# Layer 1's q and k stacks with 64 rows in each half, in a four-layer cross-attention kernel

### What is the reference?

```python
q = hidden_state @ Wq + bq
k = encoder_hidden_state @ Wk + bk
v = encoder_hidden_state @ Wv + bv
q = q.reshape(b, l, KVH, GROUPS, HD).transpose(0, 2, 3, 1, 4)
...
scores = jnp.einsum('bkgld,bksd->bkgls', q, k) * scale
scores = scores + encoder_attention_mask[:, :, None, :, :]
attn = jax.nn.softmax(scores, axis=-1)
out = jnp.einsum('bkgls,bksd->bkgld', attn, v)
out = out.transpose(0, 3, 1, 2, 4).reshape(b, l, H)
out = out @ Wo + bo
x = out + hidden_state
```

### Which lines change?

The 64 rows of a half are laid out in groups of four. In k, copies 0, 1 and 2 of a dimension take the rows 0, 1 and 2 of its group; row 3 of the first two groups holds ones, and row 3 of the other fourteen holds zeros. In q, row 3 of every group is filled with zeros before the copies arrive, and "maxT" later overwrites row 3 and row 7. Maxima and scores both multiply all 64 rows. One DMA now writes a copy of q for both halves, where two did, and a fill of 32 rows is added to each of the four q stacks.

```diff
--- before.py
+++ after.py
@@ -534,7 +534,9 @@
             eng.wait_ge(split_stacked[part_of(step)], 16 * sum(stacks_of(s) for s in same))
 
         def stacks_of(step):
-            return LAYERS[step[1]].copies * (2 if step[1] == 1 else 1)
+            if step[1] != 1:
+                return LAYERS[step[1]].copies
+            return 6 if step[0] == "k" else 4
 
 
         def wait_stacked(eng, g):
@@ -543,7 +545,7 @@
             for half in range(LAYERS[n].halves):
                 wait_split_stacked(eng, ("k", n, 0 if n == 1 else u, half))
             if n == 1:
-                eng.wait_ge(rows1_in, 32)
+                eng.wait_ge(rows1_in, 64)
             elif n == 3:
                 eng.wait_ge(krow3_in[u], 32 if u < 2 else 64)
             else:
@@ -761,9 +763,9 @@
 
                         sp.wait_ge(pv_done, last_pv(unit_at(0, 3)))
                         sp.dma_start(cx, tokens(A["ctx_2048"])).then_inc(ctx_in, 16)
-                        ones_at = LAYERS[1].row
                         for base in (0, 64):
-                            fill(ks1[base + ones_at:base + ones_at + 2], 64, rows1_in)
+                            fill(ks1[base + 3:base + 8:4], 64, rows1_in)
+                            fill(ks1[base + 11:base + 64:4], 96, rows1_in)
                         sp.dma_start(mask_raw[:, :, :], A["maskT"].rearrange("(c p) s -> p c s", p=P)).then_inc(maskT_in, 16)
 
                         wait_moved(sp, ("v", 0, NT - 1))
@@ -799,6 +801,8 @@
                             fill_key_rows()
                         low, high = parts[part_of(step)]
                         stacking = ((0, high), (2, high), (1, low)) if kind == "q" else ((0, high), (1, high), (2, low))
+                        if (kind, n) == ("q", 1):
+                            fill(qs1[u % 2][3:P:4], 96, split_stacked[part_of(step)])
 
                         sp.wait_ge(hi_done, N_QK[step])
                         for i, part in stacking:
@@ -809,9 +813,11 @@
                                 sp.dma_start(stack[hd * i:hd * (i + 1)].bitcast(F32), part[:, 0:wide_of(step)]
                                              ).then_inc(split_stacked[part_of(step)], 16)
                                 continue
+                            if kind == "q":
+                                sp.dma_start(qs1[u % 2][i:P:4].bitcast(F32), part[:, :]).then_inc(split_stacked[part_of(step)], 16)
+                                continue
                             for base in (0, 64):
-                                stack, src = (qs1[u % 2], part[base:base + 64, :]) if kind == "q" else (ks1, part[:, :])
-                                sp.dma_start(stack[base + hd * i:base + hd * (i + 1)].bitcast(F32), src
+                                sp.dma_start(ks1[base + i:base + 64:4].bitcast(F32), part[:, :]
                                              ).then_inc(split_stacked[part_of(step)], 16)
                     elif kind == "maxT":
                         u, L = step[2], LAYERS[n]
@@ -823,7 +829,7 @@
                                 sp.dma_start(q_of(g)[L.row + 1 + i:L.row + 2 + i].bitcast(F32).rearrange(
                                     "o j (t n) -> o (j t) n", n=P), part[0:4 * L.qt, :].bitcast(F32)).then_inc(mrow_in, 16)
                                 continue
-                            sp.dma_start(q_of(g)[L.row + i:P:64].bitcast(F32).rearrange("o j (t n) -> o (j t) n", n=P),
+                            sp.dma_start(q_of(g)[3 + 4 * i:P:64].bitcast(F32).rearrange("o j (t n) -> o (j t) n", n=P),
                                          part[:, :].bitcast(F32)).then_inc(mrow_in, 16)
                     elif kind == "heads" and n == 1:
                         u = step[2]
@@ -1061,7 +1067,7 @@
                         kh = j if L.kheads == 4 else 0
                         for a in range(2):
                             head, tile = (j + 2 * a, t) if n == 1 else (j, t + a)
-                            rows = stack_rows(L, head, L.row + (n != 1))
+                            rows = stack_rows(L, head, 64 if n == 1 else L.row + 1)
                             last = nc.tensor.matmul(early_bank(e)[:, a, :], q_head(g, head)[rows, tile * P:(tile + 1) * P],
                                                     k_of(g, h, kh)[rows, :], start=True, stop=True)
                         last.then_inc(emax_full, 1)
@@ -1071,7 +1077,7 @@
                         wait_stacked(pe, g)
                         o = take_ring(step)
                         kh = j if L.kheads == 4 else 0
-                        rows = stack_rows(L, j, L.row + (n != 1))
+                        rows = stack_rows(L, j, 64 if n == 1 else L.row + 1)
                         nc.tensor.matmul(o[:, :], q_head(g, j)[rows, t * P:(t + 1) * P], k_of(g, h, kh)[rows, :],
                                          start=True, stop=True).then_inc(ring_full[False], 1)
                     elif kind == "maxT":
@@ -1101,7 +1107,7 @@
                         for a in range(L.heads):
                             j = s % per + 2 * a if n == 1 else s % per * L.heads + a
                             kh = j if L.kheads == 4 else 0
-                            rows = stack_rows(L, j, L.row + (2 if n == 1 else 3))
+                            rows = stack_rows(L, j, 64 if n == 1 else L.row + 3)
                             o = in_slot(score_banks[:, 2 * (i % 2):2 * (i % 2) + 2, :], n, a)
                             last = nc.tensor.matmul(o, k_of(g, kt // NT, kh)[rows, kt % NT * P:(kt % NT + 1) * P],
                                                     q_head(g, j)[rows, 0:L.queries], start=n != 1 or s in BY_PRODUCT,
```

### Where does the old version spend its time?

One profiled execution on the slowest core, in us unless ns is written; L12 is line 12 of the kernel. 1 busy time (PEld: TensorE's weight loads), 2 busy tenths in 40 slices (PEclk: granted clock), 3 DMA queues, 4 the chain that ended last, 5 costly groups with the idle time before them and its releaser, 6 DMA issues.

```text
span 854.3 us, 10168 instructions; the slowest of 8 cores (830.5 to 854.3 us)
## 1 busy us (share of the span) xinstructions
PE 733.2 (86%) x3648; PEld 454.8 (53%) x3648; DVE 434.2 (51%) x816; ACT 378.2 (44%) x507; POOL 164.9 (19%) x144
## 2 busy tenths in 40 slices
PE   5748989879999788989899889678998769999598
PEld 3536433767887543433333366553446547555587
DVE  3709562648642465464656165464624452581573
ACT  5312656034332245564775814226553213655351
POOL 1313311103014500010240001435311210400100
PEclk9879899989999865675755699889999969999699
DMA  9596500293224510020300033985004975700430
GB/s 232 115 129 115 112 2 2 62 226 111 99 99 152 82 51 1 2 39 1 87 2 1 2 81 42 180 124 111 2 3 91 122 102 145 126 2 2 147 148 25
DMA packets 37843, 67.84 MB, mean 79 GB/s; under 512 B 3458, under 2 KB 6211, under 8 KB 37796
## 3 DMA queue, kind: packets, MB, share of 16 engines
q1 hardware_dynamic: 22484, 37.32, 25.9%
q10 hardware_dynamic: 15312, 29.89, 11.0%
HBM read 40.75 MB, written 0.52 MB: 48 GB/s over the span
## 4 chain that ended last, share of the span: by engine, by line
PE 59%; DMA 15%; DVE 12%; issue 5%; ACT 5%; POOL 2%; SPq 2%; ACTq 0%; DVEq 0%; POOLq 0%
PE bank L957 7%; PE bank L1075 7%; PE score_banks L1106 6%; PE bank L958 6%; PE bank L959 6%; PE bank L1136 5%; PE bank L1157 4%; DMA ks<-part_full 4%; PE bank L1159 4%; PE score_banks L1198 2%; PE score_banks L1199 2%; PE score_banks L1200 2%; DMA w<-in_down 2%; DMA qs<-nm_lo 2%; PE score_banks L1118 2%
## 5 line engine op out<-in xcount | busy, mean ns | idle before, releaser
L1310 ACT ACTIVATE pt<-score_banks 128x1024 f32<-128x1024 f32 x160 | 160.0, 1020 | 117.4 <-PE score_banks L1106 96.2
L1499 DVE CUSTOM_DVE_ANT_0 bank<-bank,wide 128x512 f32<-128x512 f32 x108 | 73.5, 707 | 60.6 <-PE bank L1075 60.3
L884 POOL TENSOR_TENSOR part_full<-part_full,part_high 128x512 fp32r<-128x512 f32 (+1 forms) x33 | 40.0, 1214 | 269.6 <-ACT part_high L1295 269.6
L1485 DVE TENSOR_REDUCE mcol<-score_banks 128x2 f32<-128x1024 f32 x48 | 56.9, 1223 | 66.1 <-PE score_banks L1065 66.1
L1272 ACT ACTIVATE w_high<-w 128x512 fp32r<-128x512 f32 (+1 forms) x116 | 67.0, 615 | 52.7 <-DMA w<-in_down 14.6
L1502 DVE TENSOR_REDUCE mcol<-bank 128x1 f32<-128x512 f32 x96 | 64.7, 685 | 49.1 <-PE bank L1075 48.4
L957 PE MATMUL bank<-x_high,w_high 128*128 128x512 f32 (+1 forms) x208 | 78.5, 378 | 7.1 <-ACT rden L1332 5.7
L958 PE MATMUL bank<-x_high,w_low 128*128 128x512 f32 (+1 forms) x208 | 76.5, 368 | 0.0
L959 PE MATMUL bank<-x_low,w_high 128*128 128x512 f32 (+1 forms) x208 | 76.0, 365 | 0.0
L698 POOL TENSOR_TENSOR w_low<-w,w_high 128x512 fp32r<-128x512 f32 (+1 forms) x48 | 58.9, 1244 | 74.0 <-ACT w_high L1272 73.9
L1075 PE MATMUL bank<-ks 48*128 48x512 f32 x108 | 59.8, 641 | 10.3 <-DVE mcol L1499 8.5
(11 more groups left out here) (167 smaller groups left out, 1315.4 us busy)
## 6 DMA issues: line engine op xcount, KB each, us to landing
ks<-part_high SPq DMA_DIRECT2D x28, 256.0 KB, 7.1
w<-in_up ACTq DMA_DIRECT2D x7, 1024.0 KB, 7.0
w<-in_down ACTq DMA_DIRECT2D x6, 1024.0 KB, 5.4
qs<-part_high SPq DMA_DIRECT2D x20, 256.0 KB, 7.5
w<-in_o ACTq DMA_DIRECT2D x4, 1024.0 KB, 7.6
ks<-part_full SPq DMA_DIRECT2D x14, 256.0 KB, 7.5
w<-in_q ACTq DMA_DIRECT2D x3, 1024.0 KB, 5.5
w<-in_v ACTq DMA_DIRECT2D x3, 1024.0 KB, 5.4
```

The costliest lines, as they stand in the source:

```text
L1310: nc.scalar.activation(pt[:, i % PTB], score_banks[:, 2 * (i % 2):2 * (i % 2) + 2, :], ACT.Exp, scale=L.scale).then_inc(exp_done, 1)
L1499: nc.vector.tensor_tensor_reduce(bank[:, :], bank[:, :], wide[:, 0, t, :], 1.0, LOWEST, ALU.add, ALU.max, col).then_inc(free_of(step), 1)
```

### What were the times without the change?

| | before |
|---|---|
| time, median of 3 runs | 853.12 us (852.6 to 859.1) |
| the profiled execution: its own time | 856.11 us |
| its span in the trace (slowest core, core 5) | 854.3 us |
| span of the eight cores | 830.5 (core 6) to 854.3 us (core 5) |
| mean granted TensorE clock, core 5 and core 6 | 0.858 and 0.903 |
| busy, core 5: PE, DVE, ACT, POOL | 733.2, 434.2, 378.2, 164.9 us |
| share of the chain of waits: PE, DMA, DVE, ACT | 59%, 15%, 12%, 5% |

### Faster or slower?

The edit saved 3.2% of the run time.

The changed kernel takes 830.02 us in the median of four runs (825.0 to 856.2), the kernel before 856.11 us beside it (852.6 to 869.8). The ratio 0.9675, with a 95% interval of 0.9617 to 0.9733, is that of the fast runs alone, without runs such as the 856.2 us, in which the cores of one die show a lower granted clock than the others (0.82 to 0.86 against 0.89 to 0.93). On the chips of the experiments whole times of one kernel spread widely (the kernel before: 855.0 to 898.9 us on one chip), and in most of the traces there several cores were granted 0.81 instead of 1.00 in stretches ahead of layer 1. So the experiments are read by stage and core instead.

What follows compares the result with a forecast made beforehand. TensorE, slowed by its clock, was taken to bound layer 1. Of 50 us less matmul time, 25 us was counted and 18 us taken, with under 1 us from fills and DMAs either way: 835 us, range 815 to 857.

Steps and rivals of the forecast that it cites:

- layer 1 is bound by TensorE at half its full clock, and more rows tip it to the full clock: Layer 1: TensorE is the bound at a granted clock of 0.50; 64 rows likeliest tip much of it to full clock.
- maxima and scores come down to 416 ns, 50 us of matmul time, half of it on the path, and 18 us of that in the end: Layer 1: 108 maxima of 641 ns and 128 scores of 616 ns approach 416 ns; 50 us, 25 counted, 18 taken.
- the added fill and the fewer stacking transfers are worth under 1 us either way: Layer 1's stacks: fills issued ahead of q's copies, six stacking DMAs become four; under 1 us expected either way.
- the clock answers to something that the rows don't change, and the fills delay each q stack by about 1 us: Layer 1: clock stays at 0.50, fills delay each of four q stacks about 1 us; 857 us, no separate chance given.

### Why the forecast held, and where it missed

The main cause of the measured 26 us is TensorE's clock in layer 1's scores and maxima, the products of q and k that feed the exponential and the row maxima. Take as the stage the time from the first to the last of layer 1's 128 score matmuls. In the changed kernel it has a granted clock of 0.88 to 0.95 on the eight cores, in the kernel before of 0.63 to 0.81 with as many matmuls on 48 or 50 rows, and it takes 149.1 us in the median core instead of 173.1: 24 us. With 64 rows multiplied but each copy kept on 16 neighbouring rows (the old layout), it took 152.6 us; with the copies on every fourth row (the new layout) and only 48 rows multiplied, 175.7 us. So the rows do it, not the interleaving. They shift the odds rather than fix the clock: single cores got 0.84 (156.2 us) in a second trace of the kernel before and 0.90 (150.0 us) with 50 rows in the new layout.

- The step "layer 1 is bound by TensorE at half its full clock, and more rows tip it to the full clock" held. A matmul takes the same time at either row count where the clock is the same: the shortest maxima took 387 ns with 48 rows and 385 ns with 64, the longest 792 ns with both. Fewer of them ran at 1.2 GHz: the granted clock of the stage is 0.92 instead of 0.63 on these two cores.
- The step "maxima and scores come down to 416 ns, 50 us of matmul time, half of it on the path, and 18 us of that in the end" came out close for reasons that partly cancel. They came down to 480 and 499 ns, which is 108 x 161 ns + 128 x 117 ns = 32 us, not 50. Left out of that sum were the products of probabilities and v in the same stretch (256 of 898 ns, now 658 ns; busy 51.9 us, now 37.4 us) and the products that add the mask (32 of 663 ns, now 520 ns), which get the same clock. TensorE's busy time in the stage fell by 41 us (163.9 to 123.0 us, slowest cores), and the stage by 33 us on those two, 24 us in the median.
- The step that failed is "the added fill and the fewer stacking transfers are worth under 1 us either way". They were judged by issues alone, and where the copies land was left out. The stacks of q and k hold copies of each head's rows, written by transfers inside SBUF; those of k land on every fourth of 64 rows now instead of 16 neighbouring ones. In the stretch where layer 1's k stack is written, core 2's transfers ran at about 240 GB/s instead of 104 to 184, and the weights of layer 0's MLP, which are loaded at the same time, landed in 13.1 instead of 16.8 us. Layer 1's first maximum came 7.7 us earlier on core 2 (288.3 to 280.6 us). Some 6 us of that are a wait behind those weights that is gone (3.7 us there, 3.7 to 6.4 us on the eight cores) and 2 us less between layer 1's input and its first maximum. With 48 or 50 rows multiplied in the new layout that early start was there too (278.2 to 285.5 us on the cores that held 1.00 from 100 to 160 us).
- The strongest way to the other side, "the clock answers to something that the rows don't change, and the fills delay each q stack by about 1 us", didn't come about. The clock rose, and the maxima of the changed kernel wait almost only for VectorE (12.1 of 13.0 us of idle time before them on core 7), not for their stacks. Fills can cost time in another place: in the old layout, with zero fills on neighbouring rows, the wait ahead of the MLP rose from 3.7 to 7.8 us on core 2.
- That the forecast of 835 us lies near the measured 830 us owes something to luck. The stage gave 24 us in the median core where 18 were counted, and the earlier start gave 7.7 us on core 2 where nothing was; a granted clock of 0.81 on some cores took part of this back. In the profiled run the slowest core was core 7, which had 0.81 from 100 to 160 us, ahead of layer 1, where all cores of the trace before had 1.00; its first maximum came at 296.6 us, later than before (291.3 us), and its span fell by 14.4 us. Core 2, without that, gained 34.7 us (840.7 to 806.0 us). Cores 4 and 5 lost 12.6 and 8.0 us behind the stage, with 0.77 from 500 to 600 us where they had 0.93 and 0.91. What decides which cores get 0.81 isn't shown; the kernel before had it ahead of layer 1 as well, on four cores of its second trace.

### What carries over to other kernels?

When a stage has a low granted clock although TensorE is busy through most of it, look at how many rows its matmuls fill: padding 48 or 50 rows to 64 with zeros made no matmul longer at the same clock here and took 20 to 24 us off a stage of 173 us. When a copy is spread over partitions anyway, try destination rows that are far apart rather than neighbouring, and look at which other transfers run at the same time. Judge such a change by the stage and by core first, as the slowest of eight cores can hide part of it: the kernel's time fell by 26 us, and core 2's span by 34.7 us.

### What did the runs show of the hardware?

- With 48 and 50 rows the granted clock was 0.63 although TensorE was busy 163.9 of 181.0 us (core 5); with 64 rows it was busy 123.0 of 148.2 us, a smaller share, and held 0.92 (core 7). In the old layout, scores alone at 64 rows were nearly enough (154.1 us in the median core, against 152.6 us with both), maxima alone less (161.0 us).
- Rows of zeros were enough: with the old layout the added rows were zeros in k and, but for the two rows of the maximum, in q, and the stage still came to 152.6 us.
- While copies inside SBUF landed on 16 neighbouring partitions, core 2's transfers ran at 104 to 184 GB/s, loads from HBM among them: the 1,024 KB of the context took 18.0 us to land, and 10.2 us when the copies' rows were spread. With copies and fills both on neighbouring rows it took 23.0 us.
